# Preparing the second half of a Mamba scan inside its first half

## What was changed

The first half's two `q` are prepared ahead of the scan; the second half's tanh, silu, projection, parts, softplus and `du` are done between the steps of the scan's first half. For these two, ScalarE makes the half-scaled input of silu as well (VectorE made both parts before), and GpSimd the last additions of the softplus and `du`. The loads of the in-projection and the conv taps come first and have a semaphore of their own; the taps are turned ahead of the context. The products of the attention start two or three steps later and are partly put together. The parts of `B` and `C` take three operations in place of four. The first half's scan is unrolled (14 of its 16 steps were a hardware loop). The last quarter of the second weights is loaded once the second `du` is made, because `exp_v`, `th` and `ln_late` now lie in its place.

```diff
         def _(sp):
-            sp.dma_start(ctx_nat[:], io["ctx_1024"]...).then_inc(s.ctx_in, 16)
             for dst, src in (
                 (wip[:], io["L0_xattn_in_proj_w"]...),
                 (cw[:], io["L0_xattn_conv_w"]...),
+            ):
+                sp.dma_start(dst, src, allow_slow_non_contiguous=True).then_inc(s.w_in, 16)
+            sp.dma_start(ctx_nat[:], io["ctx_1024"]...).then_inc(s.ctx_in, 16)
+            sp.dma_start(xs[:], io["x"]...).then_inc(s.x_in, 16)
...
+            sp.wait_ge(s.du_made, 4)
+            load_w2(3)
...
         def _(pool):
+            def late_softplus(i):
+                late = lambda t, q: t[:, q % 2, cols(1)]
+                if i in (6, 7):
+                    low_part(i - 4)
+                if i in (8, 9):
+                    q = i - 6
+                    pool.wait_ge(s.relu_made, q + 1)
+                    pool.wait_ge(s.low_made, q + 1)
+                    pool.tensor_tensor(late(delta, q), late(delta, q), th[:, q % 2], ALU.add).then_inc(s.low_added, 1)
+                if i in (10, 11):
+                    q = i - 8
+                    pool.wait_ge(s.ln_made, q + 1)
+                    pool.wait_ge(s.low_added, q + 1)
+                    pool.tensor_tensor(late(delta, q), late(delta, q), ln_late[:, q % 2], ALU.add).then_inc(s.delta_made, 1)
+                if i in (12, 13):
+                    q = i - 10
+                    pool.wait_ge(s.delta_made, q + 1)
+                    pool.tensor_tensor(late(du, q), late(delta, q), late(cu, q), ALU.mult).then_inc(s.du_made, 1)
...
-                    for i in range(2):
-                        step(p, i, i)
-                    with pool.Fori(1, DS // 2) as m:
-                        for i in range(2):
-                            step(p, 2 * m + i, i)
+                    for i in range(DS):
+                        step(p, i, i % 2)
+                        late_softplus(i)
...
         def _(act):
             tanh_u(0)
             tanh_u(1)
             tanh_z(0)
             tanh_z(1)
-            tanh_u(2)
             tanh_z(2)
+            projected(0)
             tanh_z(3)
-            tanh_u(3)
+            falling_exp(0)
+            falling_exp(1)
+            rising_part(0)
+            rising_part(1)
+            act.wait_ge(s.z_made, 2)
+            log_of(0)
+            log_of(1)
...
+            for i in range(DS):
                 step(0, i, i // 2, i % 2)
-                if i == 4:
+                if i == 0:
+                    tanh_u(2)
+                    tanh_u(3)
+                if i == 2:
+                    projected(1)
+                if i in (4, 5):
+                    falling_exp(i - 2)
+                    rising_part(i - 2)
+                if i == 6:
+                    log_of(2)
+                    log_of(3)
+                if i == 7:
                     act.wait_ge(a.wqkT_psum, 1)
                     act.copy(flat(wqkT, 2 * P), bank[:, 7, 0:2 * P]).then_inc(a.wqkT_made, 1)
...
         def _(pe):
+            def late_channels(i):
+                if i == 1:
+                    projections(1)
+                if i == 2:
+                    delta_in(2)
+                if i == 4:
+                    pe.wait_ge(s.hi_made, 4)
+                    pe.wait_ge(s.parts_made, 6)
+                    delta_in(3)
...
             for i in range(DS - 2):
                 broadcast_b(0, i + 2, (i + 2) // 2, i % 2)
+                late_channels(i)
                 attention_matrices(i)
                 broadcast_c(0, i + 1, (i + 1) // 2, 1 - i % 2)
                 ysum(0, i, i % 2)
...
         def _(dve):
+            for i in range(DS):
+                step(0, i, i % 2)
+                if i == 0:
+                    silu_u(2)
+                    silu_u(3)
+                if i == 2:
+                    split_parts(1)
+                if i in (4, 5):
+                    high_part(i - 2)
```

More of the change, by code:

```diff
@@ L342, in flamingo_two_layer_kernel @@
         r2 = ExitStack()
+        sb("w2_early", [P, E0 * 3 // 4, 2, DM], on=r2)
+        exp_v = sb("exp_v", [P, 4, CH], on=r2)
+        th = sb("th", [P, 2, CH], on=r2)
+        ln_late = sb("ln_late", [P, 2, CH], on=r2)
+        r2.close()
+        r2 = ExitStack()
         wgu = sb("wgu", [P, E1 * 2, 2, H1], on=r2)
@@ L386, in flamingo_two_layer_kernel @@
         r3b.close()
+        sb("scan_hold", [P, 12, CH], on=r3)
+        part = sb("part", [P, CH], on=r3)
+        part16 = sb("part16", [P, CH], BF16, on=r3)
+        dtl = sb("dtl", [DR, CH], on=r3)
+        wxT = sb("wxT", [P, 2, P], on=r3)
+        dtpT = sb("dtpT", [DR, 2, P], on=r3)
         r3.close()
@@ L614, in _ @@
                 (cw[:], io["L0_xattn_conv_w"].rearrange("(h p) k -> p h k", p=P)),
+            ):
+                sp.dma_start(dst, src, allow_slow_non_contiguous=True).then_inc(s.w_in, 16)
+            sp.dma_start(ctx_nat[:], io["ctx_1024"].rearrange("b (s p) d -> p (b s) d", p=P)).then_inc(s.ctx_in, 16)
+            sp.dma_start(xs[:], io["x"].rearrange("b (s p) d -> p (b s) d", p=P)).then_inc(s.x_in, 16)
+            for dst, src in (
                 (cb[:], io["L0_xattn_conv_b"].rearrange("(h p) -> p h", p=P)),
@@ L765, in _, with low_part @@
             pool.tensor_tensor(rstd[:], vareps[:], minus_half[:], ALU.pow).then_inc(s.rstd_made, 1)
-            for q in range(4):
+            def low_part(q):
                 pool.wait_ge(s.w_made_1, q + 1)
                 pool.tensor_tensor(th[:, q % 2], exp_v[:, q], th[:, q % 2], ALU.subtract).then_inc(s.low_made, 1)
+            def late_softplus(i):
[16 more added lines that the diff above has]
+                    pool.tensor_tensor(late(du, q), late(delta, q), late(cu, q), ALU.mult).then_inc(s.du_made, 1)
+            for q in range(2):
+                low_part(q)
             def step(p, t, slot):
@@ L776, in step @@
                         pool.wait_ge(s.b_copied, t + 1)
-                    if not (isinstance(t, int) and t < 2):
+                    if t >= 2:
                         pool.wait_ge(s.scanned, 2 * (t - 2) + h + 1)
+                    if t in (0, DS):
+                        pool.wait_ge(s.du_made, 2 * p + h + 1)
                     pool.tensor_tensor(inflow[:, slot, h], du[:, h, cols(p)], b_sb[:, slot],
                                        ALU.mult).then_inc(s.inflow_made, 1)
[L782 to L787, removed]
             for p in range(2):
                 if p == 0:
-                    for i in range(2):
-                        step(p, i, i)
-                    with pool.Fori(1, DS // 2) as m:
-                        for i in range(2):
-                            step(p, 2 * m + i, i)
+                    for i in range(DS):
+                        step(p, i, i % 2)
+                        late_softplus(i)
                 else:
@@ L864, in _ @@
         def _(act):
+            act.wait_ge(s.consts, 4)
+            act.activation(std[:, 0:1], minus_half[:, 0:1], ACT.Tanh)
+            act.wait_ge(s.wcT_psum, 2)
+            act.wait_ge(s.wcT_made, 1)
+            act.copy(flat(wcT, CH, CH), bank[:, 3]).then_inc(s.wcT_made, 1)
             for i in range(2):
[L866 to L867 removed]
                 act.wait_ge(s.ctxT_psum, i + 1)
@@ L932, in step @@
                 for h in range(2):
-                    if not (isinstance(t, int) and t < 1):
+                    if t in (0, DS):
+                        act.wait_ge(s.delta_made, 2 * p + h + 1)
+                    if t >= 1:
                         act.wait_ge(s.scanned, 2 * (t - 1) + h + 1)
@@ L957, in _ @@
                     act.copy(flat(router1, 2 * E1), bank[:, 7, 2 * P:2 * P + 2 * E1]).then_inc(a.wqkT_made, 1)
[L958 to L966, removed]
+                if 9 <= i <= 11:
+                    for c in ((0, 1), (2,), (3,))[i - 9]:
+                        act.wait_ge(a.qk_psum, c + 1)
+                        act.activation((qT, kT)[c // 2][:, cols(c % 2)], bank[:, (0, 7)[c % 2]], ACT.Identity,
+                                       bias=bqk[:, c // 2:c // 2 + 1]).then_inc(a.qk_made, 1)
+                if 12 <= i <= 14:
+                    act.wait_ge(s.low_made, 4)
+                    for b in ((0, 1), (2,), (3,))[i - 12]:
+                        act.wait_ge(a.e_psum, b + 1)
+                        act.copy(flat(att, 2 * L, b * 2 * L), bank[:, (0, 7)[b % 2]]).then_inc(a.e_copied, 1)
             for i in range(DS):
@@ L1119, in _ @@
             pe.wait_ge(s.consts, 2)
+            for k in range(TAPS):
+                for h in range(2):
+                    c = (k % 2) * 2 + h
+                    pe.wait_ge(s.wcv_made, 2 * k + h + 1)
+                    mm = pe.transpose(bank[:, 2 + k // 2, c * P:(c + 1) * P], wcv[:, h, k, :], ident[:])
+                if k % 2 == 1:
+                    mm.then_inc(s.wcT_psum, 1)
             pe.wait_ge(s.ctx_in, 16)
@@ L1124, in _, with conv, projections, delta_in @@
                     mm.then_inc(s.ctxT_psum, 1)
```

(122 more changed lines are left out.)

167 lines of the change are left out of this document (60 added, 107 removed).

## What the kernel has to compute

```python
def mamba(hidden, z, in_proj_w, conv_w, conv_b, x_proj_w, dt_proj_w, dt_proj_b, A_log, D):
    x = einsum('ed,bld->bel', in_proj_w, hidden)
    xc = depthwise_causal_conv(x, conv_w)              # 4 taps
    u = silu(xc + conv_b)
    x_dbl = einsum('ke,bel->bkl', x_proj_w, u)
    dt_lo, Bm, Cm = split(x_dbl)                       # 8, 16, 16 rows
    delta = softplus(einsum('er,brl->bel', dt_proj_w, dt_lo) + dt_proj_b)
    A = -exp(A_log)
    # for each position l:
    #   state = state * exp(delta_l * A) + (delta_l * u_l) * B_l ;  y_l = state . C_l
    y = (ys + D * u) * silu(z)
    return y.T

x = x + tanh(g_xattn[0]) * mamba(ctx, layernorm(x), ...)
x = x + tanh(g_ffn[0]) * moe0(layernorm(x), ...)       # 32 routed experts, top 6
x = x + tanh(g_xattn[1]) * attention(layernorm(x), ctx, ...)
x = x + tanh(g_ffn[1]) * moe1(layernorm(x), ...)       # 16 routed experts, top 2
```

## Where the time went without the edit

| | before |
|---|---|
| median of 3 runs | 492.08 us (491.65 to 493.74) |
| profiled execution's own time | 493.94 us |
| its span | 492.0 us |
| mean granted TensorE clock | 0.927 of full speed |
| busy: PE / DVE / ACT / POOL | 412.6 / 345.1 / 241.9 / 284.1 us |

### One profiled run, no edit

The page is one execution under the profiler, slowest core; times in us unless marked ns, Lnnn a source line. Parts: engine busy times, 40 slices in busy tenths (PEclk is TensorE's granted clock), DMA queues, the critical chain, the costliest instruction groups (busy, mean ns, idle before and its releaser), DMA issues.

```text
span 492.0 us, 8775 instructions
## 1 busy us (share of the span) xinstructions
PE 412.6 (84%) x2000; PEld 290.2 (59%) x2005; DVE 345.1 (70%) x931; ACT 241.9 (49%) x604; POOL 284.1 (58%) x275
## 2 busy tenths in 40 slices
PE   3985188977579999889999999999997968999930
PEld 2431033433234374679999999999985844788820
DVE  2957899999999989835556554444458859466652
ACT  2267366765475544535655555455542643444510
POOL 5104776767576610277777776887778002776273
PEclk9976589999999999799999999999998988899985
DMA  7987889990010010856666666676552794477354
GB/s 181 228 178 141 153 266 340 337 334 2 1 43 0 1 45 0 232 154 186 183 191 186 182 183 187 135 143 160 180 174 76 204 313 124 132 199 187 116 153 142
DMA packets 77990, 78.36 MB, mean 159 GB/s; under 512 B 11102, under 2 KB 72888, under 8 KB 77944
## 3 DMA queue, kind: packets, MB, share of 16 engines
q1 hardware_dynamic: 68056, 53.46, 37.8%
q0 software_dynamic: 9888, 24.37, 20.4%
HBM read 45.34 MB, written 32.46 MB: 158 GB/s over the span
## 4 chain that ended last, share of the span: by engine, by line
PE 49%; DVE 11%; issue 5%; DMA 4%; POOL 2%; POOLq 1%; ACT 1%; DVEq 0%; SPq 0%; ACTq 0%
PE bank L1465 10%; PE bank L1499 7%; PE bank L1500 7%; PE bank L1469 5%; PE bank L1455 5%; PE bank L1481 4%; PE bank L1503 2%; DMA xg<-xn_rows,tok_of 2%; DVE slot_hot L1931 2%; DVE prod L1652 2%; PE bank L1175 2%; DVE state L1644 2%; PE bank L1326 1%; PE bank L1311 1%; POOL inflow L779 1%
## 5 line engine op out<-in xcount | busy, mean ns | idle before, releaser
L779 POOL TENSOR_TENSOR inflow<-du,b_sb 128x512 f32<-128x512 f32 x64 | 79.9, 1271 | 32.2 <-ACT b_sb L931 27.3
L835 POOL DMA_INDIRECT xg<-xn_rows,tok_of x80 | 76.2, 953 | 37.6 <-issue 21.5
L1965 DVE TENSOR_SCALAR yt<-bank,wcol 128x256 f32<-128x256 f32 x110 | 53.0, 482 | 44.5 <-PE bank L1500 42.8
L1644 DVE TENSOR_TENSOR_SCAN state<-bank,inflow 128x512 f32<-128x512 f32 x64 | 74.7, 1205 | 2.2 <-POOL inflow L779 2.2
L1078 ACT ACTIVATE hidT<-bank,b1T 88x128 f32<-88x128 f32 x158 | 49.1, 358 | 39.0 <-PE bank L1481 37.1
L1069 ACT COPY xgT<-bank 128x256 f32<-128x256 f32 x110 | 40.9, 372 | 47.7 <-PE bank L1455 47.4
L1175 PE MATMUL bank<-prod,ident 128*128 128x512 f32 x128 | 63.3, 619 | 0.5 <-DVE prod L1652 0.5
L1465 PE MATMUL bank<-w,xgT 128*128 x316 | 60.2, 313 | 0.0
L935 ACT ACTIVATE bank<-delta,a_neg 128x510 f32<-128x510 f32 x64 | 44.0, 690 | 30.4 <-DVE state L1644 30.0
L1499 PE MATMUL bank<-w,hidT 88*128 x158 | 47.5, 382 | 0.0
L1465 PEld LDWEIGHTS bank<-w,xgT 128*128 128x128 f32 x316 | 47.3, 190 | 0.1
(11 more groups left out here) (267 smaller groups left out, 785.9 us busy)
## 6 DMA issues: line engine op xcount, KB each, us to landing
y_rows<-yt SPq DMA_DIRECT2D x110, 128.0 KB
y_rows<-ctxT SPq DMA_DIRECT2D x26, 512.0 KB, 7.0
w<-in_L_ffn_rw SPq DMA_DIRECT2D x8, 1408.0 KB, 10.4
wgu<-in_L_ffn_Wg SPq DMA_DIRECT2D x4, 512.0 KB, 8.0
wgu<-in_L_ffn_Wu SPq DMA_DIRECT2D x4, 512.0 KB, 7.4
wd<-in_L_ffn_Wd SPq DMA_DIRECT2D x2, 1024.0 KB, 8.6
xn_rows<-xn SPq DMA_DIRECT2D x12, 128.0 KB, 3.7
xg<-xn_rows,tok_of POOLq DMA_INDIRECT x80
```

What stands on the lines that cost most here:

```text
L779: pool.tensor_tensor(inflow[:, slot, h], du[:, h, cols(p)], b_sb[:, slot], ALU.mult).then_inc(s.inflow_made, 1)
L835: pool.indirect_dma_start(ring_slot(ly, t), None, ly.rows, bass.IndirectOffsetOnAxis(ap=tok_of[:, t:t + 1], axis=0)).then_inc(lp.gathered[ ...
L1644: dve.tensor_tensor_scan(state[:, h], bank[:, DECAY_BANK[h]], inflow[:, slot, h], 0.0, ALU.mult, ALU.add).then_inc(s.scanned, 1)
L1965: dve.tensor_scalar(yt[:, t % R, :], bank[:, 6 + t % 2, 0:DM], wcol[:, t % 4:t % 4 + 1], None, ALU.mult).then_inc(lp.y_made, 1)
```

## Measured

New time over old: 0.985, so faster.

The changed kernel takes 486.96 us (484.65 to 487.63, 4 runs); the kernel before took 492.91 us in the runs beside it. The ratio is 0.985, with a 95% interval from 0.9813 to 0.9888: 7.4 us by the ratio, 6 us by the medians. The range of the prediction (475 to 489) holds it; the forecast of 481.5 us asked for about 10 us, so for 3 to 4 us more than came.

What follows compares the result with a forecast made beforehand. VectorE was taken to bound the scan, which waited until all four batches were prepared. Terms -22.5 + 4.8 + 4 + 3.5 gave about -10 us: 481.5 us forecast, range 475 to 489.

Steps and rivals of the forecast that it cites:

- -22.5 + 12.3: First scan 22.5 us earlier, near 34.5 us, against 4.8, 4 and 3.5 us added in the scan's first half.
- 14 us from the second silu to the scan: Ahead of the scan: 27 us of preparation serve four batches; half of that work is about 14 us.
- a silu 3 us sooner: First half's silu ends at 20.5 us, not 23.5, with two weight loads to wait for in place of eight.
- 4.8 us of VectorE work: Scan's first half: seven added operations (two silu products, three parts, two high parts) at 0.69 us each, on the bound.
- 3.5 us of ScalarE: Steps 4 to 6: tanh, abs, exp, relu, log and two more table loads exceed ScalarE's gaps; 3.5 us, an estimate.
- GpSimd's term: Eight scan steps get one more operation at 1.49 us: 4.0 us a step against roughly 3.5, about 4 us in all.
- All behind it should stay: The scan's second half and everything behind it stay as they are, with no time added.
- The case for the other side: Scan loop passes on every delay: eleven shared steps lose 2 us each, 22 us more, about 494 us; slower 0.07.

## Review

### Why the prediction was right, and which of its terms were not

**The main cause: the scan starts 21.2 us earlier and pays 12.3 us of it back in its first half, and 2.0 us behind it.** Before the change the first scan stood at 56.95 us, after it at 35.76 us. The first half of the scan (16 states) grew from 54.9 to 67.3 us. Up to the end of the first routing 8.8 us are kept, and at the end of the span 6.8. The prediction's sum was -22.5 + 12.3, about 10 us; the 3.4 us that are missing are 1.3 at the start of the scan and 2.0 behind the first routing.

**Half the preparation is half the time, about.** The prediction took 14 us from the second silu to the scan and a silu 3 us sooner; it was 15.5 us and 3.2. It put the first scan at 34.5 us. The start is explained by both parts: with the new order of loads and turns alone the scan came 5.6 us earlier, at 51.35 us, and the kernel took 0.991 of the time before; with the late half put back ahead of the scan (all else as changed) it came at 56.5 us and the gain was gone (1.0016). In time the cheap part did much: the order alone gave 4.4 of the 7.4 us. The prediction gave it 3 of its 22.5 us; that TensorE's steps would then run ahead of the fall of the clock (3.78 to 1.98 us each) was not in it.

**The first half: the sum was right by luck, its make-up wrong.** The prediction added 4.8 us of VectorE work, 4 us of GpSimd and 3.5 us of ScalarE: 12.3 us, and 12.3 us it was. By the steps of the changed kernel it was made up otherwise: 8.3 us in the four steps with VectorE's late work, 1.2 in the step of ScalarE's two table loads, 1.1 in five steps that GpSimd paces, and 1.7 in a step that waits for the attention's products on TensorE, for which the prediction had no term. And the terms do not add up: two kernels built from the changed one show how they overlap.

- With one operand of the late silu products and parts read from PSUM, same operations at the same places, the first half fell to 62.5 us and the kernel to 0.9762 of the time before. The term that was too small is the price of 0.69 us for each of VectorE's seven late operations. It was read where GpSimd was idle. In the scan GpSimd is at its inflows most of the time (two of 1.27 us in a step of 3.43), and there the seven took 8.2 us. 2.3 of the 4.8 us that this run gained are shorter operations; 1.5 us are a step whose attention products ran at a lower granted clock in the changed kernel and need not belong to it.
- Without VectorE's late work at all, the first half still took 62.0 us, 7.1 more than before. That is what the others cost: a step that waits for the second half's projection (3.1 us, part of it because TensorE ran at 1.2 GHz there), two table loads of ScalarE (1.3), GpSimd's third operation in five steps (1.1). VectorE's unstretched late work costs half a microsecond on top.

So GpSimd's term was too large: the prediction took 1.49 us for its added operation and 0.5 us a step in eight steps. The operation took 1.26 us, which made 3.69 us a step (2.51 + 1.26, less a small overlap) against 3.43, and it set the pace in five steps only.

**"All behind it should stay" failed.** The second half of the scan and the first routing took the same 100.4 us. But the first expert loop with the second routing took 207.3 us instead of 204.0, because GpSimd's gathers fell 0.9 us behind VectorE's additions there: two of them were issued beside long additions, took 2.28 and 2.68 us in place of 0.95, and the next addition waited 2.9 us. The 3.3 us are in the four traces of kernels with the whole change and in none of the others; unrolling GpSimd's or VectorE's scan loop alone did not bring them (204.2 and 204.8 us). A shift of some tenths of a microsecond decides whether they are lost; what causes it is open.

**The case for the other side** was that each of eleven shared steps loses 2 us. The steps with late work lost 2.7, 3.3, 1.3, 1.0, 1.2 and 1.7 us, but five GpSimd steps lost 1.1 us together and the others nothing, since waits and late work overlap. By its own numbers (22.5 us gained, 22 us lost) this case would have ended level with the kernel before, near 491.6 us, and not at 494.

### What to carry to other kernels

Work moved into a loop is priced by what runs beside it there: take the duration from a place where the same neighbour is busy, and look whether an operand can come from PSUM. Try the new order of loads by itself first: here it gave more than half of the gain. When work is added to several engines of one loop, the costs overlap; take the engine's late work away in a run before calling it the bound. Compare stretches between landmarks to the end of the kernel, since a later stage that depends on who issues first can take back part of the gain.

### What the runs showed of the hardware

**VectorE and GpSimd block one another over SBUF.** A silu product with both inputs in SBUF took 0.69 us at 17 to 20 us with GpSimd idle and up to 1.75 us beside the inflows; four inflows beside it took 5.84 instead of 4.97 us. With one input in PSUM the two products took 1.28 us in all and the inflows 4.97. The scan and its products, which have one input in PSUM, kept 1.21 and 0.67 us throughout. The Trainium skill, page "SBUF — State Buffer", section "Who interferes with whom", says that a VectorE instruction with two SBUF inputs contends with a GpSimd one that reads SBUF, and that with at most one SBUF input, outside certain modes, it does not contend; the same page, section "Summary: rules for kernel authors", says that the second to issue waits for the first to finish. The trace agrees, with 2.62 against 1.28 us. Two operations with a single input, in SBUF, were stretched too: a high part from 0.43 to 1.38 us, the cast of a part from 0.42 to 0.76 us. PSUM has a price of its own for the cast: from there it took 0.69 us.

**It holds for GpSimd's gathers too.** Issued alone one takes 0.95 us. Beside VectorE's addition of 128x1792 elements, with both inputs in SBUF, one took 2.28 us, and beside that of 128x2048 elements 2.68 us; each ended 0.8 us after the addition did.

**The clock made an early start worth more than its own time.** With loads and turns reordered alone, TensorE's second projection and the product behind it fell from 3.78 to 1.98 us each, because they ran ahead of the fall of the clock; before, the granted clock was 0.60 from 30 to 36 us and 0.50 (1.2 GHz) from 36 to 42 us, after TensorE had been busy for 5.3 of the 6 us up to 30 us. What made it fall there is not settled.
